# A graph network's edge stage on eight cores: which tiles are wide, how v and u are made, and where the warm-up stands

## The diff under test

It sets another list of wide tiles: tiles 0, 1, 4, 6, 8, 10, 12 of batch 0 and tiles 0, 2, 4, 8, 10, 12 of every other batch, so 49 wide tiles in all, where there were 52. VectorE and ScalarE make y of tiles 0 and 1 together, four rows each; ScalarE makes tile 2 and VectorE tile 3, and GpSimd begins with the pair after them. The relus of the first pairs are put earlier in ScalarE's program. v and u of two batches are computed into one bank and copied by one instruction, in four parts. Three warm-up products stand ahead of the first products, where four stood behind them. The edge weights are fetched by the queue of SyncE, the node and output weights two chunks earlier; the sum on the output weights moves three pairs later on GpSimd, and their preparation on ScalarE four pairs later.

```diff
-WIDE = ((1, 3, 5, 7, 9, 11, 13), (1, 3, 5, 7, 9, 11, 13), (3, 5, 7, 9, 11, 13), (1, 3, 5, 7, 9, 11, 13),
-        (3, 5, 7, 9, 11, 13), (1, 3, 5, 7, 9, 11, 13), (3, 5, 7, 9, 11, 13), (3, 5, 7, 9, 11, 13))
-FIRST_Y = 3
+WIDE = (((0, 2, 1), (4, 14, 2)),) + (((0, 6, 2), (8, 14, 2)),) * 7
+FIRST_Y = 4
+DVE_FIRST, ACT_FIRST = (0, 1, 4, 5), (2, 3, 6, 7)
-RELU_LEAD = (2,)
-WARM_UP = 4
+RELU_LEAD = (3, 4, 5, 6, 7, 7)
+WARM_UP = 3
-PARTS = ((1, 5), (5, 8))
-PE_EARLY = (6, 9, 16, 18, 24)
-ACT_EARLY = ((0, 3), (0, 4), (1, 0), (1, 1), (1, 5))
+PARTS = ((1, 3), (3, 5), (5, 7), (7, 8))
+PE_VU, PE_ROWS = (6, 11, 23, 29), 17
+ACT_VU, ACT_ROWS = ((0, 2), (0, 5), (1, 4), (1, 7)), (1, 1)
-ACT_BIAS, ACT_PREP, ... = (0, 6), (1, 2), ...
+ACT_BIAS, ACT_PREP, ... = (0, 6), (1, 6), ...
...
@@ SyncE
             sp.dma_start(first_pack[:], pack).then_inc(first_pack_in, DMA)
+            sp.dma_start(edge_sb[:], edge_pack).then_inc(edge_pack_in, DMA)
...
-                if c == 8:
+                if c == 6:
                     sp.dma_start(node_sb[:], node_pack).then_inc(node_pack_in, DMA)
                     sp.dma_start(out_sb[:], out_pack).then_inc(out_pack_in, DMA)
-                if c == 14:
+                if c == 12:
                     sp.dma_start(adj_nat[:], adj_n).then_inc(adj_nat_in, DMA)
@@ GpSimd
                 if b and p == 0:
-                    pool.wait_ge(early_saved, vu_saves(b))
+                    pool.wait_ge(vu_saved, (b + 1) // 2)
...
-                if pair == PAIRS + 1:
+                if pair == PAIRS + 4:
                     pool.wait_ge(out_pack_in, DMA)
@@ ScalarE
-            act.dma_start(edge_sb[:], edge_pack).then_inc(edge_pack_in, DMA)
...
+            def save_vu(part):
+                lo, hi = PARTS[part]
+                act.wait_ge(vu_done, part + 2)
+                src = node_bank[:].rearrange("p (s b n) -> p s b n", s=2, b=2)[:, :, 0:hi - lo, :]
+                nc.scalar.activation(vu[:, part, :, 0:hi - lo, :], src, ACT.Copy).then_inc(vu_saved, 1)
...
-            for tile in range(1, FIRST_Y):
-                first_y(tile)
+            first_y(0, ACT_FIRST)
+            first_y(1, ACT_FIRST)
+            first_y(2, range(TJ))
@@ VectorE
-            for n in range(TJ):
-                ins = nc.vector.tensor_scalar(y_ring[:, 0, n, :], first_ps[:, 0:N], first_vu[:, 1, n:n + 1], 0.0,
-                                              ALU.add, ALU.max)
+            for tile, nodes in ((0, DVE_FIRST), (1, DVE_FIRST), (3, range(TJ))):
+                for n in nodes:
+                    j = tile * TJ + n
+                    ins = nc.vector.tensor_scalar(y_ring[:, tile // 2, tile % 2 * TJ + n, :], first_ps[:, 0:N],
+                                                  first_vu[:, 1, j:j + 1], 0.0, ALU.add, ALU.max)
...
@@ TensorE
+            def vu_products(part):
+                lo, hi = PARTS[part]
+                if part == 0:
+                    pe.wait_ge(x_in, DMA)
+                else:
+                    pe.wait_ge(vu_saved, part)
+                if part == 2:
+                    pe.wait_ge(rows_saved, 1)
+                for side, w in enumerate((w_v, w_u)):
+                    ins = nc.tensor.matmul(node_bank[:, side * 2 * N:(side * 2 + hi - lo) * N], w,
+                                           flat(x_sb[:, lo:hi]), start=True, stop=True)
+                ins.then_inc(vu_done, 1)
...
-            first_products()
             pe.wait_ge(zeros_set, 1)
             for _ in range(WARM_UP):
                 nc.tensor.matmul(z_ps[:, 0, 0:HALF, :].rearrange("p j i -> p (j i)"), zeros[:, 0:H], zeros[:],
                                  start=True, stop=True)
+            first_products()
             pe.wait_ge(edge_pack_in, DMA)
```

More of the change, by code:

```diff
@@ L29 @@
 GROUPS = ((0, 1), (2, 3), (4, 5), (6,), (7,))
-PARTS = ((1, 5), (5, 8))
-PE_EARLY = (6, 9, 16, 18, 24)
-ACT_EARLY = ((0, 3), (0, 4), (1, 0), (1, 1), (1, 5))
+PARTS = ((1, 3), (3, 5), (5, 7), (7, 8))
+PE_VU, PE_ROWS = (6, 11, 23, 29), 17
+ACT_VU, ACT_ROWS = ((0, 2), (0, 5), (1, 4), (1, 7)), (1, 1)
 PE_NODE = (4, 9, 13)
-ACT_BIAS, ACT_PREP, ACT_NODE, ACT_ROOT = (0, 6), (1, 2), (2, 4), 6
+ACT_BIAS, ACT_PREP, ACT_NODE, ACT_ROOT = (0, 6), (1, 6), (2, 4), 6
 DVE_NORM = (29, 30, 30, 31, 31)
@@ L80, in build_gnn @@
         first_vu = sb("first_vu", [H, 2, N])
-        v = sb("v", [H, B, N])
-        u = sb("u", [H, B, N])
+        vu = sb("vu", [H, len(PARTS), 2, 2, N])
         b_wide = sb("b_wide", [H, N])
@@ L120, in build_gnn @@
         first_saved = sem("first_saved")
-        early_mm = sem("early_mm")
-        early_saved = sem("early_saved")
+        vu_saved = sem("vu_saved")
+        rows_mm = sem("rows_mm")
+        rows_saved = sem("rows_saved")
         b_wide_set = sem("b_wide_set")
@@ L146, in wide, with wide_pieces @@
         def wide(tile):
-            return tile % TILES in WIDE[tile // TILES]
+            return any(tile % TILES in range(*some) for some in WIDE[tile // TILES])
+        def wide_pieces(a, b):
+            if all(at >= 8 for at, _, _ in WIDE[b][1:]) and WIDE[b][1] == tuple(
+                    n + 8 * (k < 2) for k, n in enumerate(WIDE[b][0])):
+                some = slice(*WIDE[b][0])
+                return [a.rearrange("p (a t n) -> p a t n", a=2, n=TJ)[:, :, some, :]]
+            return [a.rearrange("p (t n) -> p t n", n=TJ)[:, slice(*some), :] for some in WIDE[b]]
         def relu_lead(pair):
@@ L180, in freed @@
             return before + (1 if wide(tile) else half + 1)
-        def vu_saves(b):
-            return 0 if b == 0 else 2 if b < PARTS[1][0] else 4
         def v_of(b):
-            return v[:, b, :] if b else first_vu[:, 0, :]
+            return vu[:, (b - 1) // 2, 0, (b - 1) % 2, :] if b else first_vu[:, 0, :]
         def u_of(b):
-            return u[:, b, :] if b else first_vu[:, 1, :]
+            return vu[:, (b - 1) // 2, 1, (b - 1) % 2, :] if b else first_vu[:, 1, :]
         def flat(a):
@@ L262, in _, with first_y @@
             nc.scalar.activation(root_in[:], root_in[:], ACT.Sqrt)
-            act.dma_start(edge_sb[:], edge_pack).then_inc(edge_pack_in, DMA)
-            def first_y(tile):
-                for n in range(TJ):
+            def first_y(tile, nodes):
+                for n in nodes:
                     j = tile * TJ + n
@@ L271, in first_y, with save_rows @@
                         ins.then_inc(first_y_act, 1)
[L273 to L280, removed]
+            def save_vu(part):
[3 more added lines that the diff above has]
+                nc.scalar.activation(vu[:, part, :, 0:hi - lo, :], src, ACT.Copy).then_inc(vu_saved, 1)
+            def save_rows():
+                act.wait_ge(rows_mm, 1)
+                nc.scalar.activation(b_rows[:], node_bank[:, 0:H], ACT.Copy).then_inc(rows_saved, 1)
             def relu_y(pair):
@@ L297, in save_wide @@
                 act.wait_ge(wide_summed, wides(TILES * (b + 1) - 1))
[L298 to L302, removed]
+                for to, src in zip(wide_pieces(agg[:, b, :], b), wide_pieces(wide_sums[:, b % 2, :], b)):
+                    ins = nc.scalar.activation(to, src, ACT.Copy)
+                ins.then_inc(wide_saved, 1)
             def spread_bias():
@@ L358, in _ @@
                         root(ends[b])
-                    if (b, p) in ACT_EARLY:
-                        save_early(ACT_EARLY.index((b, p)))
+                    if (b, p) in ACT_VU:
+                        save_vu(ACT_VU.index((b, p)))
+                    if (b, p) == ACT_ROWS:
+                        save_rows()
                     if (b, p) == ACT_BIAS:
@@ L379, in _ @@
             dve.wait_ge(first_saved, 1)
-            for n in range(TJ):
-                ins = nc.vector.tensor_scalar(y_ring[:, 0, n, :], first_ps[:, 0:N], first_vu[:, 1, n:n + 1], 0.0,
-                                              ALU.add, ALU.max)
-                if n % HALF == HALF - 1:
-                    ins.then_inc(first_y_dve, 1)
+            for tile, nodes in ((0, DVE_FIRST), (1, DVE_FIRST), (3, range(TJ))):
+                for n in nodes:
+                    j = tile * TJ + n
+                    ins = nc.vector.tensor_scalar(y_ring[:, tile // 2, tile % 2 * TJ + n, :], first_ps[:, 0:N],
+                                                  first_vu[:, 1, j:j + 1], 0.0, ALU.add, ALU.max)
+                    if n % HALF == HALF - 1 or n % HALF == 1 and nodes == DVE_FIRST:
+                        ins.then_inc(first_y_dve, 1)
             dve.wait_ge(edge_pack_in, DMA)
@@ L470, in first_products, with bias_rows @@
                 nc.tensor.matmul(first_ps[:, N:2 * N], w_u, first_x, start=True, stop=True).then_inc(vu_done, 1)
-            def early_product(k):
-                if k == 0:
+            def vu_products(part):
+                lo, hi = PARTS[part]
+                if part == 0:
                     pe.wait_ge(x_in, DMA)
                 else:
[L477 to L485, removed]
+                    pe.wait_ge(vu_saved, part)
```

(20 more changed lines are left out.)

## What the kernel has to compute

```python
e_in = jnp.concatenate([innode, outnode], axis=-1)       # x of both ends of every edge i, j
node2edge = jax.nn.relu(e_in @ W_e1 + b_e1)              # 128 x 128 edges, 128 wide: y below
edge2edge = jax.nn.relu(node2edge @ W_e2 + b_e2)         # z before the relu
out = jnp.einsum('bij,bijh->bjh', adj, edge2edge)        # agg
out = jax.nn.relu(out @ W_n1 + b_n1)
out = jax.nn.relu(out @ W_n2 + b_n2)
out = jnp.concatenate([x, out], axis=-1) @ W_out + b_out
x = _layernorm(x + out, axis=-1)
```

## The kernel as it stood

| | before |
|---|---|
| median of 3 runs | 265.71 us (265.11 to 282.93) |
| profiled execution, device time | 265.18 us |
| profiled span of core 3, the slowest | 263.4 us (cores: 259.1 to 263.4) |
| TensorE busy | 246.3 us (93%), 594 instructions |
| VectorE busy | 240.0 us (91%), 1314 instructions |
| ScalarE busy | 238.3 us (90%) |
| GpSimd busy | 224.4 us (85%) |
| read from HBM | 68.26 MB, 260 GB/s over the span |
| mean granted TensorE clock by core | 0.982 to 0.993 |

### Profiler output for the unedited kernel

How to read it: one execution, slowest core, us unless ns; L and a number is a source line. 1 busy time by engine, 2 the same in 40 slices (tenths; PEclk the granted TensorE clock), 3 DMA queues, 4 the chain that set the end, 5 groups by cost and what they waited for, 6 DMA issues and landing times.

```text
span 263.4 us, 3849 instructions; the slowest of 8 cores (259.1 to 263.4 us)
## 1 busy us (share of the span) xinstructions
PE 246.3 (93%) x594; PEld 109.5 (42%) x594; DVE 240.0 (91%) x1314; ACT 238.3 (90%) x965; POOL 224.4 (85%) x68
## 2 busy tenths in 40 slices
PE   5999994999999999999999999999999999999982
PEld 2444441444434445344335445343334445344441
DVE  3796998299999999999999999999999999999993
ACT  5999994699996999899996999899996999949991
POOL 3999849999999999999999899999999899984000
PEclk9999999599999999999999999999999999999998
DMA  5998999999999999997799999999999999700000
GB/s 141 300 315 280 281 314 280 320 295 286 320 331 289 305 317 301 323 305 285 326 312 311 256 285 320 310 289 312 325 309 298 294 340 302 228 27 1 2 1 10
DMA packets 11588, 68.78 MB, mean 261 GB/s; under 512 B 2279, under 2 KB 2665, under 8 KB 3882
## 3 DMA queue, kind: packets, MB, share of 16 engines
q1 hardware_dynamic: 11418, 68.46, 84.5%
q10 hardware_dynamic: 144, 0.07, 0.1%
HBM read 68.26 MB, written 0.26 MB: 260 GB/s over the span
## 4 chain that ended last, share of the span: by engine, by line
ACT 36%; PE 32%; DVE 14%; DMA 10%; SPq 4%; POOL 1%; issue 1%; DVEq 0%
PE z_ps L501 28%; ACT prod L293 18%; ACT y_ring L285 16%; DVE z_ps L408 11%; DMA out_sb<-out_pack 10%; DVE prod L417 2%; SPq L201 2%; POOL y_ring L254 1%; SPq L208 1%; SPq L226 1%; PE node_bank L484 1%; PE node_bank L545 1%; PE node_bank L511 1%; PE node_bank L528 0%; PE node_bank L536 0%
## 5 line engine op out<-in xcount | busy, mean ns | idle before, releaser
L501 PE MATMUL z_ps<-y_ring,edge_sb 128*128 128x512 f32 x510 | 231.2, 605 | 4.4 <-ACT y_ring L285 4.2
L254 POOL TENSOR_TENSOR y_ring<-v,u 128x2048 f32<-128x2048 f32 x56 | 200.6, 3610 | 6.8 <-PE z_ps L501 6.0
L408 DVE SCALAR_TENSOR_TENSOR z_ps<-z_ps,neg_b_e,adj_wide 128x128 f32<-128x128 f32 x608 | 170.3, 356 | 6.9 <-PE z_ps L501 3.4
L501 PEld LDWEIGHTS z_ps<-y_ring,edge_sb 128*128 128x128 f32 x510 | 95.9, 193 | 130.6 <-issue 94.0
L285 ACT ACTIVATE y_ring<-y_ring 128x2048 f32<-128x2048 f32 (+1 forms) x63 | 127.2, 2069 | 3.4 <-POOL y_ring L254 3.4
L293 ACT ACTIVATE prod<-prod 128x128 f32<-128x128 f32 x416 | 115.9, 446 | 13.2 <-DVE prod L417 13.2
L293 ACT ACTIVATION_READ_ACCUMULATOR prod<-prod 128x1 f32 x416 | 100.0, 307 | 0.0
L408 DVE DVE_READ_ACCUMULATOR z_ps<-z_ps,neg_b_e,adj_wide 128x1 f32 x608 | 87.1, 143 | 0.0
L417 DVE SCALAR_TENSOR_TENSOR prod<-z_ps,neg_b_e,adj_wide 128x1024 f32<-128x1024 f32 x52 | 66.7, 1283 | 7.7 <-PE z_ps L501 7.1
L254 POOL TENSOR_TENSOR y_ring<-first_vu 128x2048 f32<-128x2048 f32 (+1 forms) x7 | 23.3, 3363 | 4.3 <-ACT first_vu L342 4.3
L484 PE MATMUL node_bank<-x_sb,first_pack 65*128 65x512 f32 (+1 forms) x8 | 4.5, 649 | 3.8 <-ACT v L280 3.8
(11 more groups left out here) (63 smaller groups left out, 42.9 us busy)
## 6 DMA issues: line engine op xcount, KB each, us to landing
adj_wide<-adj_t SPq DMA_DIRECT2D x60, 1024.0 KB, 30.9
adj_wide<-adj_first SPq DMA_DIRECT2D x8, 512.0 KB, 11.4
adj_nat<-adj_n SPq DMA_DIRECT2D x1, 512.0 KB, 33.0
x_sb<-x_ones SPq DMA_DIRECT2D x1, 260.0 KB
out<-y_out SPq DMA_DIRECT2D x3, 64.0 KB, 27.1
node_sb<-node_pack SPq DMA_DIRECT2D x1, 161.0 KB, 29.0
first_pack<-pack SPq DMA_DIRECT2D x1, 97.5 KB
edge_sb<-edge_pack ACTq DMA_DIRECT2D x1, 64.5 KB, 2.8
```

The source lines that it names most:

```text
L254: nc.gpsimd.tensor_tensor(y, each_v, each_u, ALU.add).then_inc(y_sum, 1)
L408: ins = nc.vector.scalar_tensor_tensor(out=e, in0=e, scalar=neg_b_e2[:], in1=adj_of(tile)[:, n, :], op0=ALU.max, op1=ALU.mult, accum_out=a ...
L501: nc.tensor.matmul(rows(z), w_e2, rows(y), start=True, stop=True).then_inc(z_ready, 1)
```

## Timing with the edit

Change in run time: -3.1%.

Over the undisturbed runs of each kernel, which all medians and ratios here are taken from, the kernel takes 256.8 us after the change and 265.4 us before (medians, 8.6 us apart). The ratio of the means is 0.969 (95% interval 0.960 to 0.979), 3.1% faster.

A forecast was written before the change was run, and what follows sets the result against it. VectorE was taken to bound the kernel, apart from the start and one hole near 46 us. On the slowest core -5 + 0.5 + 3 - 0.5 - 2 = -4 us, so 265.7 - 4.0 = 261.7 us, between 258.0 and 265.5.

The forecast's parts named there:

- the new places: VectorE in the full batches: wide tiles spread evenly, three pairs with and one without, remove about half of 3.4 us idle, -2 us.
- 2.32 us as the cost of a narrow tile: VectorE: a narrow tile in place of a wide one was taken to add 2.32 less 1.28 us.
- Three narrow tiles more: VectorE: 49 wide tiles for 52 add three narrow tiles at 2.32 less 1.28 us each, +3 us.
- The hole in batch 1: Near 46 us, GpSimd's wait for output weights leaves VectorE idle 5.0 us; fetching earlier, needing later removes it, about -5 us.
- +0.5 us back as waits for adjacency tiles: At the hole, adjacency transfers are at their limit (busy share 0.98), so some 0.5 us returns as waits for tiles.
- The start: VectorE computes 16 first rows of y for 8, but two wide first tiles and shared preparation give about -0.5 us.
- The end: After VectorE's last edge instruction: the forecast's sum has no term for it.
- The rival that the hole would come back as waits for tiles and the spreading win nothing (271 us): Narrow tiles and 2 us of first rows also paid in full, about 271 us; slower by over 2% got 0.05.
- the spreading: VectorE's full batches: wide tiles spread evenly, three pairs with and one without, claimed to save 2 us of idle time.

## Afterwards

### Why the prediction was wrong: the idle time that the new places of the wide tiles removed was undersized

The main cause of the outcome is the place of the wide tiles. A narrow tile takes eight VectorE instructions; a wide tile takes one, and ScalarE then sums its eight rows. In batches 1 to 7 the old lists had the second tile of a pair wide, in six or seven pairs in a row; the new list has the first tile of each pair wide and a pair without a wide tile in the middle of the batch. In batches 2 to 6 VectorE needed 152.5 us before and 147.9 us after. With the new list as the only edit of the kernel before it was 147.9 us as well; with the old list put back as the only edit of the kernel after, it was 152.6 us or more. The last batch adds 0.7 us. That makes 5.4 us on the slowest core. Batch 1 gained 5.1 us more, the start and the end together took 2.4 us back, and the core's span fell by 8.0 us.

**The forecast priced the new places at -2 us, about half of the 3.4 us in which the profile shows VectorE idle; this is the step that failed.** With two of the three added narrow tiles at +2 us, it gave batches 2 to 7 about nothing, where 5.4 us were won. Two errors are in it. First, the idle time was larger. The kernel after does two narrow tiles more in batches 2 to 6, 0.97 us each (2.17 us from start to start of a narrow tile, 1.20 of a wide one), in 147.9 us in which the profile shows no wait of VectorE. The kernel before so had about 146 us of work in 152.5 us, and 6.6 us of idle time, where the busy column shows 3.8 us in the 150 us from 78 to 228 us. Part of a wait hides in the busy column, since an instruction busy for 355 ns is followed by the next one after 270 ns: the tile that VectorE began at 129.91 us came 0.33 us late, with a gap of only 0.19 us in its busy time. Second, the places removed all of it and not half. Batches 2, 4 and 6, which have the node layers and six wide tiles in both kernels, went from 31.8 us to 30.1 us each. (The forecast also read 2.32 us as the cost of a narrow tile. That entry of the chain runs to the end of the tile's last accumulator read, 0.15 us after the next tile could start; with 1.28 us for a wide tile read the same way, the difference of 1.04 us was near the 0.97.)

How the place acts, the timeline of ScalarE shows at the start of batch 4. Before, VectorE began the batch at 135.62 us, and ScalarE came to its first sum of a wide product at 143.45 us, after 2.02 us of waiting. The first line is GpSimd's sum for the relu that ScalarE began at 145.47 us:

```profile
133.82 3.61 POOL L254 TENSOR_TENSOR y_ring<-v,u 128x2048 f32<-128x2048 f32 x1 [0.26 <-PE z_ps L501]
...
139.07 2.35 ACT L285 ACTIVATE y_ring<-y_ring 128x2048 f32<-128x2048 f32 x1
143.45 0.31 ACT L293 ACTIVATE prod<-prod 128x128 f32<-128x128 f32 x1 [2.02 <-DVE prod L417]
145.47 1.96 ACT L285 ACTIVATE y_ring<-y_ring 128x2048 f32<-128x2048 f32 x1
147.27 0.52 ACT L324 ACTIVATE node<-node_bank,node_sb 128x256 f32<-128x256 f32 x1
```

After, VectorE began it at 130.65 us with a wide tile, and ScalarE was at the sums at 131.96 us:

```profile
130.75 0.39 ACT L304 ACTIVATE agg<-act_bank 128x48 f32<-128x48 f32 x1
131.96 0.31 ACT L298 ACTIVATE prod<-prod 128x128 f32<-128x128 f32 x1 [0.82 <-DVE prod L425]
133.98 1.96 ACT L290 ACTIVATE y_ring<-y_ring 128x2048 f32<-128x2048 f32 x1
```

ScalarE also makes the relu of y, TensorE's input, one pair of tiles at a time, and the relu of a later pair stands behind these sums in its program. The Trainium skill, page "PSUM — Partial Sum Buffer", section "Engine vs sequencer instructions", says that ScalarE's queue is strictly first in, first out. The trace agrees: the relu that began at 145.47 us had its input from GpSimd at 137.43 us, and in the 2.02 us of waiting it was not pulled ahead.

In a wide pair ScalarE has 3.80 us of work (a relu of 1.80 and sums of 2.00 us) where VectorE asks for a pair every 3.36 us, so in a run of such pairs it falls behind from whatever lead it has. A product from the first tile of a pair reaches it one narrow tile, 2.17 us, sooner. Where it comes from the second tile, the lead is used up: in batches 2 to 6 of the slowest core a pair's relu ended 1.3 to 5.6 us (median 2.3) before VectorE began the pair in the kernel before, and 4.4 to 6.8 us (median 5.2) in the kernel after. TensorE then waits for relus (15.8 us of its weight loads' idle time from 78 to 228 us before, 3.3 after), enters the node products late and feeds VectorE late. One place of this, VectorE before, where the first half of tile 46 (the last but one of batch 2) comes 0.6 us late after the wide one:

```profile
99.57 1.28 DVE L417 SCALAR_TENSOR_TENSOR prod<-z_ps,neg_b_e,adj_wide 128x1024 f32<-128x1024 f32 x1
101.39 0.36 DVE L408 SCALAR_TENSOR_TENSOR z_ps<-z_ps,neg_b_e,adj_wide 128x128 f32<-128x128 f32 x1 [0.54 <-PE z_ps L501]
```

The runs fit this. With six wide pairs in a row the five batches took 147.9 to 148.3 us with the first tile of each pair wide and 152.0 to 152.3 us with the second; starting the run one pair later with first tiles changed nothing (147.9 us on most cores); the last two were run once each. With second tiles but a gap in the middle of the batch they took 148.6 to 149.8 us: either feature repairs nearly all, the old list had neither. So the runs show that the place is the cause. That the order of relu and sums inside ScalarE's program is the link was read from the traces; no run with another order was made.

**Three narrow tiles more were priced at +3 us.** This was too much as well. With two wide tiles fewer in batches 2 to 6 of the kernel before, in the old places, these five batches took 1.0 us more, half a microsecond a tile, and the kernel 267.2 us, ratio 1.007 (1.002 to 1.012). With 13 wide tiles in two batches again but in the new places (three more in all) the five batches took 147.1 to 148.7 us by core, where the kernel after took 147.9, and the kernel 256.2 us, ratio 0.963 (0.956 to 0.970), not clearly another time than 256.8. So the fewer wide tiles bring nothing; the places do.

**The hole in batch 1 was priced at -5 us, +0.5 us back as waits for adjacency tiles.** The hole was the time that VectorE lost near 46 us because GpSimd waited for the output weights. Its price was right in batch 1, which went from 35.1 to 30.0 us between the slowest cores. With the weights fetched and used as in the change, and nothing else of it, batch 1 took 29.1 to 30.3 us on every core. But the kernel then took 262.6 us, ratio 0.988 (0.979 to 0.997), about 3 us less and not 5: on its slowest core VectorE lost 6.4 us to late adjacency tiles ahead of batch 1. In the kernel after the waits for adjacency tiles up to the end of batch 1 came to 4.7 us on the slowest core, where they were 3.0 us in the kernel before, so 1.7 us came back rather than 0.5. The two longest of them after:

```profile
DVE z_ps L416 <- DMA adj_wide<-adj_t: 2.2, 1, 2.2
DVE prod L425 <- DMA adj_wide<-adj_t: 1.5, 1, 1.5
```

**The start was priced at -0.5 us.** It got worse, by 1.5 us on the slowest core up to batch 1. VectorE writes 16 rows of y ahead of its first tile and begins it at 9.1 us for 8.2 us, and it reached batch 1 at 39.1 to 41.7 us, where it was 39.1 to 40.2 us before. With the warm-up ahead of the first products TensorE stood idle for 1.3 us before its first edge product, which began at 5.54 us for 5.98; nothing of that lead is left at VectorE's first tile. The parts of the start weren't tried one by one.

**The end was priced at nothing.** From VectorE's last edge instruction it took 0.9 us more. TensorE's last three steps, the node products of the last batch, ran at a granted clock of 0.50 after the change and of 1.00 before, and took 0.79, 0.80 and 0.69 us for 0.49, 0.49 and 0.43, which is 0.9 us together. The second of them, before and then after:

```profile
258.49 0.49 PE L536 MATMUL act_bank<-node,node_sb 128*128 128x128 f32 x2 [0.46 <-ACT node L324]
```

```profile
249.92 0.80 PE L549 MATMUL act_bank<-node,node_sb 128*128 128x128 f32 x2 [0.46 <-ACT node L327]
```

TensorE had stood idle for 3.5 us in front of these products after the change, and for 1.0 us at most before it. The misses at the start and at the end went the other way than the large one, and so brought the forecast nearer to the measured time by chance.

**The rival that the hole would come back as waits for tiles and the spreading win nothing (271 us)** did not come about: of it, only the waits for tiles were there, at 0.2 to 4.7 us by core up to the end of batch 1, about as in the kernel before (0 to 3.2 us).

### What to carry to other kernels

When engines share a loop at nearly the same pace, compare the distance between fixed points of the work on the critical engine, not its busy share: here the busy column showed 3.8 us of idle time where 6.6 us could be won. Where a slower helper engine gets occasional work from the critical one and has other duties queued behind it, hand that work over as early in the period as the data allow; the amount of the work mattered less here (0 to 1 us) than its place (4.6 us). A short wait for a late input in front of everything else, as that for the output weights, can cost its full length or more on the slowest core (4.2 us of waiting, about 5 us of batch 1) and is cheap to move.

### What the runs showed of the hardware

The five batches from 2 to 6 take the same time on all eight cores within 0.05 us in both kernels, while batch 1 differed by up to 3.5 us between the cores of one run; so a difference of 1 us between two placements is seen in the five batches without many runs.

TensorE ran at a granted clock of 1.00 (2.4 GHz) on the slowest core from 78 to 228 us in both kernels. After its idle time of 3.8 us near 46 us before the change it ran at 0.50 (1.2 GHz) for the next 6 us.

Part of what the hole cost goes with this clock, as two cores show. In the kernel before, TensorE stood idle for 2.8 us on core 2 and for 2.9 us on core 4 at the same place. On core 2 the clock stayed at 1.00 and batch 1 took 32.7 us; on core 4 it fell to 0.50 and batch 1 took 35.1 us. The four cores on which it fell took 33.7 to 35.1 us, the other four 31.6 to 32.7. The stretch from 46 to 52 us of core 2 and then of core 4 (TensorE first, with the number of its instructions, 16 and 8; the clock is the third figure from the end):

```profile
46.00:52.00 6.00, 6.00 (x16) 2.71 (x15) 3.89 (x18) 6.00 (x31) 6.00 (x3) 1.00 1.01 313
```

```profile
46.00:52.00 6.00, 6.00 (x8) 2.54 (x8) 1.22 (x1) 3.88 (x16) 6.00 (x3) 0.52 0.99 279
```
